# Gradient pass with four neighbouring columns on the partitions and the horizontal taps inside the contraction

**Trace summary.** One profiled execution on the slowest core, in us unless ns is written; L12 is line 12 of the kernel. 1 busy time (PEld: TensorE's weight loads), 2 busy tenths in 40 slices (PEclk: granted clock), 3 DMA queues, 4 the chain that ended last, 5 costly groups with the idle time before them and its releaser, 6 DMA issues.

```text
span 4822.8 us, 92360 instructions
## 1 busy us (share of the span) xinstructions
PE 4431.0 (92%) x23882; PEld 3396.0 (70%) x23882; DVE 4381.1 (91%) x8076; ACT 2936.5 (61%) x4554; POOL 829.2 (17%) x1427
## 2 busy tenths in 40 slices
PE   5888886369999999999999999999999999999984
PEld 2333333258888888888888888888888888888863
DVE  6999997569999999999999999999999999999984
ACT  1221213447777777777777777777777777777763
POOL 2000000012222222222222222222222222222100
PEclk9999997579999999999999999999999999999997
DMA  9999993044554444445454444454544444455465
GB/s 323 364 371 355 367 367 128 0 165 159 167 171 164 158 150 150 150 154 171 163 173 157 150 150 150 155 170 161 176 156 149 150 150 155 164 169 173 181 145 91
DMA packets 143873, 882.87 MB, mean 183 GB/s; under 512 B 25633, under 2 KB 34274, under 8 KB 109570
## 3 DMA queue, kind: packets, MB, share of 16 engines
q1 hardware_dynamic: 110306, 836.42, 49.7%
q0 software_dynamic: 33344, 44.37, 3.7%
HBM read 595.35 MB, written 285.35 MB: 183 GB/s over the span
## 4 chain that ended last, share of the span: by engine, by line
PE 73%; DMA 3%; issue 1%; DVE 1%; ACT 0%; SPq 0%; DVEq 0%; POOL 0%; ACTq 0%; POOLq 0%
PE gps L958 58%; PE yps L926 5%; PE yps L927 5%; DMA xb<-x_dram 2%; PE mps L912 1%; PE mps L913 1%; PE mps L927 1%; PE mps L926 1%; DMA out_dram<-xb 1%; DMA stage<-mixed_modes 1%; DVE x L1072 0%; DMA g_t<-mixed_modes 0%; DVE ssum L1093 0%; DVE xb L1100 0%; ACT g_t L999 0%
## 5 line engine op out<-in xcount | busy, mean ns | idle before, releaser
L958 PE MATMUL gps<-plo,hmat 128*128 128x512 f32 x6336 | 2514.0, 397 | 47.6 <-DVE plo L1080 42.7
L958 PE MATMUL gps<-phi,hmat 128*128 128x512 f32 x6336 | 2502.8, 395 | 0.0
L958 PEld LDWEIGHTS gps<-plo,hmat 128*128 128x128 f32 x6336 | 1196.9, 189 | 300.3 <-DVE plo L1080 50.3
L958 PEld LDWEIGHTS gps<-phi,hmat 128*128 128x128 f32 x6336 | 1196.8, 189 | 235.2
L1030 ACT ACTIVATE phi<-pr 128x518 fp32r<-128x518 f32 x1056 | 674.8, 639 | 1019.2 <-PE gps L958 630.8
L1024 ACT ACTIVATE sq<-gps 128x1024 f32<-128x1024 f32 x1056 | 1062.7, 1006 | 0.0
L1016 ACT ACTIVATE mag<-ssum,eps_t,gscale 128x512 f32<-128x512 f32 x1024 | 824.6, 805 | 57.5 <-issue 51.4
L1072 DVE TENSOR_TENSOR x<-xb,yps 128x520 f32<-128x520 f32 x1024 | 708.2, 692 | 63.3 <-issue 35.7
L1100 DVE SCALAR_TENSOR_TENSOR xb<-x,mean,mag 128x512 f32<-128x512 f32 x1024 | 763.2, 745 | 0.0
L1093 DVE TENSOR_TENSOR ssum<-sq 128x512 f32<-128x512 f32 x1056 | 722.2, 684 | 9.7 <-ACT sq L1024 9.5
L1080 DVE TENSOR_TENSOR plo<-pr,phi 128x518 fp32r<-128x518 f32 x1056 | 729.6, 691 | 0.9 <-ACT phi L1030 0.9
(11 more groups left out here) (115 smaller groups left out, 2500.2 us busy)
## 6 DMA issues: line engine op xcount, KB each, us to landing
xa<-x_dram SPq DMA_DIRECT2D x128, 2048.0 KB, 11.0
out_dram<-xb SPq DMA_DIRECT2D x128, 1792.0 KB
xb<-x_dram SPq DMA_DIRECT2D x64, 2080.0 KB, 10.7
xb<-x_dram SPq DMA_DIRECT2D x64, 2048.0 KB, 14.0
stage<-mixed_modes POOLq DMA_DIRECT2D x482, 64.0 KB, 2.9
out_dram<-xb SPq DMA_DIRECT2D x96, 192.0 KB
strip_y<-aside POOLq DMA_DIRECT2D x512, 16.2 KB, 2.9
g_t<-strip_y SPq DMA_DIRECT2D x2, 4160.0 KB, 30.6
```

Source lines behind the costliest of these rows:

```text
L958: last = T.matmul(gps[s.two][:, d], hmat[:, s.variant, m], part[:, s.two, w * GROUP:(w + HALF) * GROUP], start=(i == 0), stop=(i == len(to ...
```

**Timings so far.**

| what | value |
|---|---|
| time, median of three | 4824.63 us |
| the profiled execution's own time | 4824.51 us |
| its span | 4822.8 us |
| busy TensorE (PE), its weight loads (PEld) | 4431.0 us, 3396.0 us |
| busy VectorE (DVE), ScalarE (ACT) | 4381.1 us, 2936.5 us |
| DMA, mean over the span | 882.87 MB, 183 GB/s |
| a load of half a block into xb, issue to landing | 10.7 and 14.0 us |

**Computes.**

```python
# layer 0: a spectral convolution of the normalised input, 32x32 modes
xf = jnp.fft.rfft2(_gn(x), axes=(1, 2))
low = xf[:, :32, :32, :]
out_low = jnp.einsum('bxyc,xycd->bxyd', low, W)
x = x + irfft2(pad(out_low), s=(512, 512))
# layer 1: the gradient's magnitude of the pooled, normalised result
v = _gn(x)
pooled = _avg_pool3_same(v)            # 3x3 mean, edges by their own counts
grad_x = _depthwise3(pooled, kx)       # [[1,0,-1],[2,0,-2],[1,0,-1]] / 4
grad_y = _depthwise3(pooled, ky)       # its transpose
x = x + sqrt(grad_x**2 + grad_y**2 + 1e-6)
```

**Change tried.** The gradient pass puts four neighbouring columns of 32 rows on the 128 partitions. A step is now two such row blocks (28 rows of each are valid) over the full width and one group of two channels: 16 turns (image and half of the channels) of 9 tiles of 8 groups, and 16 steps for the last rows, 1168 in all. The horizontal taps sit in the matrix of the contraction, so the addition of neighbouring columns goes. For each gradient and each of the two parts (high, low) there is one matmul over all 128 partitions and two over 64 partitions that reach into the next group of four columns, all 512 columns wide. y is made by eight four-byte float matmuls of 64x32 tiles and 260 columns instead of four split ones; its factor g is copied by ScalarE alone. x is laid out for this in DRAM by the caller, the sum x + y stays in place in xb, xb has three slots, and loads and stores go by 32 partitions. The forward pass takes 16 channels and 64 columns at a time, and its statistics are half as many instructions of double size. The edge columns outside the image are made by two small matmuls and two ScalarE copies. The steps of a turn are written out instead of looped.

```diff
-HALF = W // 2
-WIN = HALF + 2
-WB = WIN + 2
-PAIRS = WB - 1
-ROW0 = [0, 124, 248, 372]
-OUT = [(0, 126), (126, 250), (250, 374), (374, 498)]
-BLOCKS = len(ROW0)
-STRIP = P // B
+CG = 2
+CH = C // CG
+HG = GROUPS // CG
+PH = 4
+ROWS = P // PH
+UP = W // PH
+UG = UP + 2
+SPAN = UG * GROUP
+RB = 2
+VALID = ROWS - 4
+BLOCKS = (H - 8) // VALID
+TILES = BLOCKS // RB
+STRIP = 8
...
+TURNS = CG * B
+STEPS = TILES * HG
+XSLOTS = 3
+SIDE = P // 2
...
+    across = [{-2: 1, -1: 1, 0: 0, 1: -1, 2: -1}, {-2: 1, -1: 3, 0: 4, 1: 3, 2: 1}]
+    hm = np.zeros((P, 3, 2, 2, P))
+    for d, (m, weight) in enumerate(zip((smooth, diff), across)):
+        down = [m[0:ROWS, 0:ROWS], m[VALID:VALID + ROWS, VALID:VALID + ROWS],
+                np.kron(np.eye(ROWS // STRIP), m[STRIP0:, STRIP0:])]
+        for v, block in enumerate(down):
+            for i in range(PH):
+                for o in range(PH):
+                    for near, apart in enumerate((i - o, i - PH - o if i >= 2 else i + PH - o)):
+                        hm[ROWS * i:ROWS * (i + 1), v, d, near, ROWS * o:ROWS * (o + 1)] = weight.get(apart, 0) * block.T
+    ghost = np.zeros((PH, ROWS, 2, ROWS))
+    for i, o, weight in ((0, 0, -1.5), (1, 0, -0.5), (0, 1, 0.5), (1, 1, 0.5),
+                         (3, 0, 0.5), (2, 0, 0.5), (3, 1, -1.5), (2, 1, -0.5)):
+        ghost[i, :, o] = weight * np.eye(ROWS)
...
+    LAG_HI, LAG_LO, LAG_GRAD, LAG_SQ, LAG_SUM, LAG_MAG, LAG_OUT = 1, 1, 2, 3, 3, 4, 5
...
+        xb = sb("xb", [P, XSLOTS, RB, UG, CH], at=gr)
+        g_t = sb("g_t", [P, 2, HG, 2, HALF_G, GROUP], at=gr)
...
+        phi = sb("phi", [P, 2, RB, SPAN], F32R, at=gr)
+        plo = sb("plo", [P, 2, RB, SPAN], F32R, at=gr)
         sq = sb("sq", [P, 2, 2, 512], at=gr)
         ssum = sb("ssum", [P, 2, 512], at=gr)
-        mag = sb("mag", [P, 2, 512], at=gr)
-        ghost = sb("ghost", [P, 4, C], at=gr)
-        yps = ps("yps", [P, 2, 512], gr)
+        mag = sb("mag", [P, 2, RB, SPAN], at=gr)
...
+        def x_of(s, columns=slice(0, UG)):
+            return xb[:, s.slot, :, columns, s.channels]
+        def wide(t):
+            return t.rearrange("p r (u c) -> p r u c", c=GROUP)
...
+                def load(n, k):
+                    for r in range(RB):
+                        row = (RB * k + r) * VALID
+                        for e in range(PH):
+                            sp.dma_start(xb[e * ROWS:(e + 1) * ROWS, k % XSLOTS, r, 1:1 + UP, :],
+                                         x[n, row:row + ROWS, e, :].rearrange("h (u c) -> h u c", c=CH)
+                                         ).then_inc(x_in[k % XSLOTS], 16)
...
+                def store(n, k):
+                    slot, row = k % XSLOTS, RB * k * VALID + 2
+                    for e in range(PH):
+                        first = e * ROWS + 2
+                        dst = out[n, row:row + RB * VALID, e, :].rearrange("(r h) (u c) -> h r u c", r=RB, c=CH)
+                        sp.dma_start(dst, xb[first:first + VALID, slot, :, 1:1 + UP, :]).then_inc(x_out[slot], 16)
+                        if k == 0:
+                            sp.dma_start(out[n, 0:2, e, :].rearrange("h (u c) -> h u c", c=CH),
+                                         xb[e * ROWS:e * ROWS + 2, slot, 0, 1:1 + UP, :]).then_inc(x_out[slot], 16)
...
+                def inverse_h(dst, rows, parity, g, block):
+                    cols = slice(block * ROWS, (block + 1) * ROWS)
+                    for e in range(PH):
+                        last = T.matmul(dst[e * ROWS:(e + 1) * ROWS], eh_t[rows, cols], g_columns(rows, parity, g, e),
+                                        start=True, stop=True)
+                    return last
...
-                def inverse_h(dst, rhs, cols):
-                    T.matmul(dst, eh_lo[:, cols], rhs, start=True, stop=False)
-                    return T.matmul(dst, eh_hi[:, cols], rhs, start=False, stop=True)
...
+                    for src, dst, column in ((slice(0, SIDE), slice(SIDE, P), 1), (slice(SIDE, P), slice(0, SIDE), UP)):
+                        to = mps[dst, 1, 320:320 + RB * CH]
+                        last = T.matmul(to, ghost_t[src], xb[src, s.slot, :, column, :], start=True, stop=True)
+                    last.then_inc(ghost_ps, 1)
...
+                    for r in range(RB):
+                        last = inverse_h(yps[:, r, 0:SPAN], slice(r * SIDE, (r + 1) * SIDE), s.parity, s.g, RB * s.tile + r)
                     last.then_inc(y_done, 1)
...
+                    kinds = [(slice(r, r + 1), r) for r in range(RB)] if s.tile == 0 and not s.strip else [
+                        (slice(0, RB), 2 if s.strip else 1)]
                     pe.wait_ge(lo_done, s.number + 1)
-                    need(pe, sq_done, s.number - 1)
-                    taps = [[(0, 0), (1, 3)], [(2, 0), (3, 1), (3, 2), (2, 3)]]
-                    for d in range(2):
-                        todo = [(m, w, part) for m, w in taps[d] for part in (plo, phi)]
-                        for i, (m, w, part) in enumerate(todo):
-                            last = T.matmul(gps[s.two][:, d], hmat[:, s.variant, m],
-                                            part[:, s.two, w * GROUP:(w + HALF) * GROUP],
-                                            start=(i == 0), stop=(i == len(todo) - 1))
+                    alone(pe, passed)
+                    def taps(d, rows, near, u, part, first=False, final=False):
+                        for blocks, v in kinds:
+                            last = T.matmul(gps[s.two][:, d].rearrange("p (r v) -> p r v", r=RB)[:, blocks],
+                                            hmat[rows, v, d, near], part[rows, s.two, blocks, u * GROUP:(u + UP) * GROUP],
+                                            start=first and blocks.start == 0, stop=final and blocks.stop == RB)
+                        return last
+                    def sides(turn):
+                        for part in (phi, plo):
+                            for half in range(2):
+                                last = taps((turn + half) % 2, slice(half * SIDE, (half + 1) * SIDE), 1, 2 - 2 * half, part,
+                                            first=(turn == 0 and part is phi), final=(turn == 1 and part is plo))
+                                if turn == 0 and part is plo:
+                                    last.then_inc(sides_done, 1)
+                        return last
+                    sides(0)
+                    for part in (phi, plo):
+                        for d in range(2):
+                            taps(d, slice(0, P), 0, 1, part)
+                    pe.wait_ge(sides_done, 2 * (s.number + 1))
+                    alone(pe, passed)
+                    last = sides(1)
                     last.then_inc(grad_done, 1)
...
+                    need(act, grad_done, s.number - 1)
+                    A.activation(wide(phi[:, s.two]), x_of(s), ACT.Copy).then_inc(hi_done, 1)
...
+                    V.tensor_tensor(x_of(s), x_of(s), wide(y), ALU.add).then_inc(x1_done, 1)
...
-                    V.tensor_tensor(plo[:, s.two], pr[:, s.two], phi[:, s.two].bitcast(F32), ALU.subtract).then_inc(lo_done, 1)
...
+                    V.tensor_tensor(wide(plo[:, s.two]), x_of(s), wide(phi[:, s.two]).bitcast(F32), ALU.subtract
+                                    ).then_inc(lo_done, 1)
...
-                def pairs(s):
-                    dve.wait_ge(x1_done, s.number + 1)
-                    V.tensor_tensor(pr[:, s.two], x1[:, s.ring, 0:PAIRS * GROUP],
-                                    x1[:, s.ring, GROUP:WB * GROUP], ALU.add).then_inc(pairs_done, 1)
...
+                        dst = xb[:, s.slot].rearrange("p r u c -> p (r u) c")[:, 1:1 + UG + UP, s.channels]
+                        m = mag[:, s.two].rearrange("p r v -> p (r v)")[:, 0:SPAN + UP * GROUP]
+                        V.scalar_tensor_tensor(dst, dst, mean1[:, bass.ds(s.column, 1)],
+                                               m.rearrange("p (u c) -> p u c", c=GROUP), ALU.add, ALU.add
+                                               ).then_inc(out_done, 1)
...
+    x = np.asarray(x).reshape(B, H, UP, PH, CG, CH).transpose(4, 0, 1, 3, 2, 5).reshape(TURNS, H, PH, UP * CH)
...
+    o = np.asarray(r.results[0]["out_dram"]).reshape(CG, B, H, PH, UP, CH)
+    return np.ascontiguousarray(o.transpose(1, 2, 4, 3, 0, 5).reshape(B, H, W, C))
...
```

More of the change, by code:

```diff
@@ L305, in image @@
                 def image(b):
[L306 to L314, removed]
@@ L726, in gradient_pass @@
-        last_steps = [(2, 0, j) for j in range(LAG_OUT)]
-        def spreads(n, j=1):
-            return j % 2 == 1 and not (isinstance(n, int) and n >= TURNS - 1)
-        def asides(n, j=0):
-            return j % 2 == 0 and not (isinstance(n, int) and n >= TURNS)
-        first_modes = g_t[:, 1].rearrange("p g w c -> p (g w c)")[:, 0:C * P].rearrange("p (c t v) -> p c t v", c=C, t=2)
-        def g_row(part, n, group, ch):
```

(199 more changed lines are left out.)

565 lines of the change are left out of this document (221 added, 344 removed).

**Estimate beforehand.** The prediction took TensorE, VectorE and ScalarE as nearly level in the gradient pass, at 2.65 us a step: 1168 steps make 3100 us, and with the other 1120 us unchanged 4220 us, range 4020 to 4560.

**After the run.** Run time went up by 3.9%.

The changed kernel takes 5007.97 us at the median (5003.94 to 5023.63, four runs), the kernel before 4824.19 us (4820.25 to 4825.41): a ratio of 1.0388, 95% interval 1.0365 to 1.0411. It is slower, where faster was forecast. The profiled execution took 5023.63 us, the slowest of the four, with a span of 5022.1 us.

The account below looks back on a forecast made before the run.

Parts of the forecast that it names:

- TensorE's step: Gradient pass: four full taps 0.92 us, half-height pairs 0.92 us, y tiles about 0.45 us, with the spread about 2.45 us.
- the work for the next turn: Gradient pass: the spread matmuls on TensorE, included in its about 2.45 us a step.
- whether tiles overlap: Gradient pass: half-height pairs run beside each other and cost 0.92 us a step, the eight y tiles together about 0.45 us.
- The other side that it named: Gradient pass: half-height and 64x32 tiles do not overlap, about 8000 us or near 5200 us; chance of slower 0.10.
- y's halves and the taps one after another with waits for loads: Gradient pass: only y's row halves and taps run in sequence, with waits for loads; kernel near 5200 us.
- The passes ahead of the gradient: Before the gradient pass: the forward pass is held by its loads and stays, within the unchanged other 1120 us.
- VectorE became lighter: Gradient pass: VectorE keeps four of five operations, about 2.45 us a step, and loses its part of making g.
- the three engines are level: Gradient pass: TensorE about 2.45, VectorE about 2.45, ScalarE about 2.4 us; they wait for each other, 2.65 us a step.
- the rest: Outside the gradient pass: the other 1120 us of the kernel stay.

**Why the prediction was wrong.**

The forecast was 4220 us and faster; measured were 5007.97 us, 3.9% slower than the 4824.19 us before. The sum failed in one term, TensorE's step. It was put together as 0.92 us for four full taps, 0.92 us for four half-height pairs and 0.45 us for y, 2.29 us (2.45 us with the work for the next turn), and it put the change from one tile shape to another at nothing, without a reason. Measured were 3.04 us in plain steps, which have no work for the next turn, and 3.41 us on the mean of all.

- **The main cause: changes of tile shape.** The change makes TensorE go through three tile shapes in each step, with four changes: 64x32 for y, 64x128 for the half-height taps, 128x128 for the full taps, 64x128 again, and back. Each costs 0.19 us. With the same matmuls put in an order with six changes the plain step took 3.42 us and the kernel 5395.87 us; with taps of one shape, and so two changes, 2.66 us and 4589.17 us; with y made by one full-size matmul as well, and the stall told of below taken away, the plain step took 2.32 us and the kernel 4238.21 us. Four changes are 0.76 us a step, and 1168 steps make that about 890 us of TensorE's time. Of it 679 us came off when they went (4916.92 us with the stall alone taken away, 4238.21 us without the changes too), since VectorE and ScalarE, busy for 2969 and 2823 us of the 3212 us of that gradient pass, then hold part of the steps. With the 91 us of the stall that is 770 of the 788 us of the miss. The Trainium skill, TensorEngine Tiling (Array Packing), Key Properties, says that changing the tiling mode, and not just the tile, drains the engine. The trace agrees in that the weight load that follows a change starts together with its own matmul, after 0.36 to 0.42 us without a load, while within one shape loads run under the matmul before; it does not show the draining itself.
- **Where the step of the prediction failed.** It priced the half-height taps and the y tiles by stretches of the kernel before in which one shape runs for long (the Fourier matmuls and the mode mixing), and by the cadence of taps that all have one shape. It asked whether tiles overlap, and had that right: the two matmuls of a half-height pair start 3 to 6 ns apart, and pairs of 256 columns behind one another go at 0.11 us. It did not ask what stands between two shapes. The taps came to 2.44 us instead of 1.84 us, and y to 0.60 us instead of 0.45 us; with one change of 0.19 us taken off, y and each stretch of taps come to within 0.05 us of what the forecast had for them.
- **The other side that it named.** It feared tiles that do not overlap (about 8000 us; its own terms, 6.3 us a step, 1168 steps and 1120 us, make nearly 8500 us), or y's halves and the taps one after another with waits for loads (near 5200 us). The second time is near the measured one, but its mechanism is not what happened: the tiles overlap, and only the first load behind a change is exposed.
- **A smaller cost that it left out.** The last rows' y is put aside in the ninth tile of each turn alone, through a buffer of two slots, and ScalarE waited there 135 us in all for small stores; TensorE paused, and behind the pauses the granted clock was 0.50 (1.2 GHz) for some us. With eight slots the kernel took 4916.92 us, 91 us less, and was still 2.0% slower than before. So the stall is about half of the loss against the kernel before, but with two of the four changes gone and the stall left in, the kernel took 4589.17 us, and there was no loss.
- **The work for the next turn.** The step that makes g for the next turn puts four 128x128 matmuls of 260 columns between the half-height taps and y, one change of shape more, and takes 0.70 us more than its neighbours, twice in a tile of eight steps: 2 x 0.70 / 8 = 0.18 us a step, near the 0.16 us that the forecast's 2.45 us leaves for it. With taps of one shape, 128x128, these matmuls follow taps of their own shape, and the same step is only 0.49 us longer than its neighbours: the 0.21 us between is again the price of a change.
- **What it had right.** The passes ahead of the gradient stayed nearly as they were (its first y starts at 984 us instead of 1020 us), VectorE became lighter (3824 us busy against 4381 us), and the three engines are level at about 2.5 us a step once the shapes do not change: 4238.21 us, beside the forecast of 4220 us. That the two are so near is partly luck: the gradient pass took 3212 us where the forecast had 3100 us, and the rest 1025 us where it had 1120 us.

Left open: how much of the 0.19 us is the wait for the last matmul to leave the array and how much the load that is no longer hidden. The trace splits it only in time: beyond the cadence about 0.09 us go before the first matmul of the new shape and about 0.10 us between it and the next. No run makes the whole result with fewer changes of shape, so how much of the price such a kernel can save is open. Nor was it tried what still holds TensorE for 2 to 4 us in the first step of every second turn with eight slots.

**What to carry to other kernels.**

Count the changes of tile shape on TensorE's path, not only the columns that stream: here each was worth 0.19 us, nearly a 512-column matmul (0.234 us), so the half-height pairs, which save four full taps a step (0.94 us), gave 0.38 us of it back for the two changes around the full taps. Small tiles pay where they save more than the changes around them cost: by these prices the pairs still save about 0.56 us a step over twelve full taps (an estimate; no run had twelve). So put the work of one shape in one long stretch, and take the larger shape where a stretch of small tiles would save less than its two changes, here 0.38 us. When a tiling is priced from another stage of a kernel, look at how long that stage stays in one shape.

**What the runs showed of the hardware.**

The cost of a change is about the same for the shapes seen here: stretches of 64x128 and of 128x128 tiles are both 0.18 to 0.19 us longer than their matmuls at cadence, and plain steps grow by 0.38 us for every two changes, from 2.66 to 3.04 to 3.42 us. Eight tiles of 64x32 start within 46 ns of each other and make one stretch of 0.60 us, the change included. One full-size four-byte matmul of 260 columns between taps of its own shape takes about 0.44 us, an estimate from the plain step without changes (2.31 - 8 x 0.234): apart from the change, the eight tiles cost no more than one matmul. In the kernel before, the matmuls for the last rows have 16 output columns and stand between 128x128 ones at 0.12 us, their usual cadence: there a narrower output by itself did not cost what a change of shape costs here. At the turn ends of the changed kernel, behind a pause of TensorE of 1.79 us, the granted clock was 0.50 (1.2 GHz) and four full taps took 2.01 us instead of 1.12 us.
